# Part of the attention output layer moved between the last heads

**Trace summary.** One profiled execution on the slowest core, in us unless ns is written; L12 is line 12 of the kernel. 1 busy time (PEld: TensorE's weight loads), 2 busy tenths in 40 slices (PEclk: granted clock), 3 DMA queues, 4 the chain that ended last, 5 costly groups with the idle time before them and its releaser, 6 DMA issues.

```text
span 619.4 us, 9423 instructions
## 1 busy us (share of the span) xinstructions
PE 586.3 (95%) x3474; PEld 543.1 (88%) x3474; DVE 409.2 (66%) x776; ACT 270.2 (44%) x450; POOL 207.3 (33%) x217
## 2 busy tenths in 40 slices
PE   2799999999999999998999999999989999999996
PEld 1799999999998997776999999888879999888885
DVE  5899997677677677997877754423787333535454
ACT  3433225333345347998325645422365333524211
POOL 4138888866169983667001000000020000000013
PEclk9899999999999999999999999999989999999999
DMA  9996666689993685000546345534151444453002
GB/s 234 395 198 117 117 112 131 131 186 234 244 193 112 115 131 96 1 1 1 97 108 151 89 126 169 171 112 125 59 103 40 130 137 137 133 178 126 6 16 87
DMA packets 107932, 78.24 MB, mean 126 GB/s; under 512 B 46329, under 2 KB 101476, under 8 KB 107504
## 3 DMA queue, kind: packets, MB, share of 16 engines
q1 hardware_dynamic: 95872, 62.21, 37.7%
q0 software_dynamic: 11808, 15.42, 13.5%
q10 hardware_dynamic: 208, 0.03, 0.0%
HBM read 70.68 MB, written 6.96 MB: 125 GB/s over the span
## 4 chain that ended last, share of the span: by engine, by line
PE 79%; DVE 10%; ACT 6%; issue 2%; DMA 1%; POOL 0%; SPq 0%; DVEq 0%; ACTq 0%
PE ps L1226 24%; PE ps L1227 24%; PE ps L1228 24%; DVE b_lo L974 2%; ACT b_hi L670 2%; PE ps L1429 1%; DMA x_sb<-in_x_dram 1%; DVE stats L831 1%; DVE a_lo L871 1%; PE ps L1263 1%; PE ps L1499 1%; DVE x_sb L1140 1%; ACT tmp L663 1%; DVE b_lo L1131 1%; DVE ring_lo L827 1%
## 5 line engine op out<-in xcount | busy, mean ns | idle before, releaser
L1226 PE MATMUL ps<-a_hi,ring_hi 128*128 128x384 f32 (+1 forms) x352 | 119.2, 339 | 0.7 <-ACT idx L619 0.5
L1227 PE MATMUL ps<-a_hi,ring_lo 128*128 128x384 f32 (+1 forms) x352 | 118.4, 336 | 0.0
L1228 PE MATMUL ps<-a_lo,ring_hi 128*128 128x384 f32 (+1 forms) x352 | 118.3, 336 | 0.0
L825 DVE TENSOR_TENSOR ring_lo<-raw,ring_hi 128x1024 fp32r<-128x1024 f32 (+2 forms) x56 | 67.2, 1218 | 54.6 <-ACT ring_hi L544 54.6
L446 POOL DMA_INDIRECT cells<-rows,place x48 | 74.9, 1560 | 32.9 <-DVE rows L933 18.6
L544 ACT ACTIVATE ring_hi<-raw 128x1024 fp32r<-128x1024 f32 (+2 forms) x56 | 57.5, 1047 | 58.5 <-PE ps L1228 58.5
L827 DVE TENSOR_TENSOR ring_lo<-ps,ring_hi 128x1024 fp32r<-128x1024 f32 x56 | 67.4, 1204 | 5.8 <-ACT ring_hi L549 5.7
L818 DVE STREAM_TRANSPOSE ps<-raw 128x1024 f32<-128x1024 f32 x56 | 70.0, 1252 | 0.3
L1226 PEld LDWEIGHTS ps<-a_hi,ring_hi 128*128 128x128 f32 (+1 forms) x352 | 66.3, 188 | 1.3 <-ACT idx L619 0.6
L1228 PEld LDWEIGHTS ps<-a_lo,ring_hi 128*128 128x128 f32 (+1 forms) x352 | 66.4, 189 | 0.1
L1227 PEld LDWEIGHTS ps<-a_hi,ring_lo 128*128 128x128 f32 (+1 forms) x352 | 66.3, 188 | 0.1
(11 more groups left out here) (232 smaller groups left out, 1262.4 us busy)
## 6 DMA issues: line engine op xcount, KB each, us to landing
raw<-in_L_gnn_W_dram SPq DMA_DIRECT2D x22, 512.0 KB, 3.8
raw<-in_L_gnn_W_self_dram SPq DMA_DIRECT2D x16, 512.0 KB, 4.7
raw<-in_L_gnn_W_neigh_dram SPq DMA_DIRECT2D x16, 512.0 KB, 4.6
cells<-d_act POOLq DMA_DIRECT2D x3, 1729.5 KB, 9.5
raw<-in_L_gnn_wq_dram SPq DMA_DIRECT2D x32, 128.0 KB, 6.1
raw<-in_L_gnn_wiq_dram SPq DMA_DIRECT2D x32, 128.0 KB, 4.6
raw<-in_L_gnn_wk_dram SPq DMA_DIRECT2D x32, 128.0 KB, 2.7
raw<-in_L_gnn_wik_dram SPq DMA_DIRECT2D x32, 128.0 KB, 3.1
```

Of the source, the lines that this page charges most:

```text
L825: eng.tensor_tensor(d, r, as32(h), ALU.subtract).then_inc(w_lo, 1)
L1226: eng.matmul(out_, l[0], r[0], start=first, stop=False)
L1227: eng.matmul(out_, l[1], r[0], start=False, stop=False)
L1228: return eng.matmul(out_, l[0], r[1], start=False, stop=last)
```

**Timings so far.**

| what | value |
|---|---|
| median of 3 runs | 620.86 us (620.77 to 621.2) |
| profiled execution, its own time | 621.23 us |
| its span in the profile | 619.4 us |
| TensorE busy | 586.3 us, 95% of the span |
| VectorE busy | 409.2 us, 66% |
| ScalarE busy | 270.2 us, 44% |
| TensorE's share of the chain that ended last | 79% |

**Computes.**

```python
h = jnp.maximum(_layernorm(x, axis=-1), 0.0)
q, k, v = x @ wq.T + bq, x @ wk.T + bk, x @ wv.T + bv      # x is h here
q2 = (q @ wiq.T + biq).reshape(N, H, D).transpose(1, 0, 2)  # k2, v2 likewise
scores = jnp.einsum('hnd,hmd->hnm', q2, k2) * scale + mask[None]
attn = jax.nn.softmax(scores, axis=-1)
out = jnp.einsum('hnm,hmd->hnd', attn, v2)
out = out.transpose(1, 0, 2).reshape(N, OUT_F)
x = x + (out @ wo.T + bo)
# three more layers follow: two-step graph convolution, two neighbour means, one sparse matrix
```

**Change tried.** The first call of the output layer, `pair(6, 0)`, is taken apart. `begin_out(t, ks)` multiplies node tile `t` for the feature groups `ks`. For tiles 0 and 1 the groups of the first seven pairs of heads are placed between the turns and the `attend` calls of heads 12 to 15 (one group of tile 1 just after `attend(15)`); tile 2 and the eighth group of all three tiles come after the last head. The sums go to banks 2, 3 and 6 (`y_of`) in place of 4, 5 and 6. `turn_probs` can now do some of its three banks. Of the second pair of weight units (50 and 51), both are turned into banks 0 and 1 between the last heads: on VectorE, `flip` of 50 before `head_sum(11)`, `lo_of_unit` of 50 before `head_sum(14)`, `flip` of 51 before `head_sum(15)`; on ScalarE the high part of 50 after `probs_hi(14)`. The split of 51 follows the last pair of heads.

```diff
             return ps[:, 4 + (i * NT + t) % 4, 0:PAIR]
+
+        def y_of(i, t):
+            return ps[:, (2, 3, 6)[t], 0:PAIR] if i == 0 else pair_out(i, t)
 
...
         def _(eng):
-            def hi_of_unit(u, s, slot_free=True):
+            def hi_of_unit(u, s, slot_free=True, bank=None):
 
...
                     eng.wait_ge(turned_up, u + 1)
-                    eng.activation(ring_hi[:, s, :], flipped(s), ACT.Copy).then_inc(w_hi, 1)
+                    eng.activation(ring_hi[:, s, :], flipped(s if bank is None else bank), ACT.Copy).then_inc(w_hi, 1)
 
...
                             probs_hi(2 * g + 2)
+                        if g == H // 2 - 2:
+                            hi_of_unit(6 * KT + 2, 2, bank=0)
                     head_side(H - 1)
...
                     eng.activation(q2[0][:, H // 2 - 1, :], heads_out[(H // 2 - 1) % 2], ACT.Copy).then_inc(end_hi, 1)
+                    hi_of_unit(6 * KT + 3, 3, bank=0)
                 if L == 2:
...
                         for j in range(2):
-                            hi_of_unit(L * KT + 2 * i + 2 + j, (2 * i + 2 + j) % SLOTS)
+                            if L == 5 or i:
+                                hi_of_unit(L * KT + 2 * i + 2 + j, (2 * i + 2 + j) % SLOTS)
                         if L == 6 and i == PAIRS - 1:
...
 
-            def flip(u, s, landed_value, plain=True):
+            def flip(u, s, landed_value, plain=True, bank=None, banks_of=None):
                 if not isinstance(u, int) or u >= 2:
-                    eng.wait_ge(w_lo, u - 1)
+                    eng.wait_ge(w_lo, u - 1 if banks_of is None else banks_of + 1)
                 eng.wait_ge(landed[s], landed_value)
-                to = flipped(s).rearrange("p (k b c) -> p k b c", b=QUADS, c=QW) if plain else                     flipped(s).rearrange("p (k c b) -> p k b c", b=QUADS, c=QW)
+                to = flipped(s if bank is None else bank)
+                to = to.rearrange("p (k b c) -> p k b c", b=QUADS, c=QW) if plain \
+                    else to.rearrange("p (k c b) -> p k b c", b=QUADS, c=QW)
                 eng.transpose(to,
...
 
-            def lo_of_unit(u, s):
+            def lo_of_unit(u, s, bank=None):
                 eng.wait_ge(w_hi, u + 1)
...
                 else:
-                    eng.tensor_tensor(ring_lo[:, s, :], flipped(s), as32(ring_hi[:, s, :]),
+                    eng.tensor_tensor(ring_lo[:, s, :], flipped(s if bank is None else bank), as32(ring_hi[:, s, :]),
                                       ALU.subtract).then_inc(w_lo, 1)
...
                         row_sums(2 * g + 3)
+                        if g == H // 2 - 1:
+                            lo_of_unit(6 * KT + 2, 2, 0)
                         head_sum(2 * g)
...
                         row_sums(2 * g + 4)
+                        if g == H // 2 - 3:
+                            u = 6 * KT + 2
+                            flip(u, 2, 16 * QUADS * (u // SLOTS + 1), False, 0)
+                        if g == H // 2 - 1:
+                            u = 6 * KT + 3
+                            flip(u, 3, 16 * QUADS * (u // SLOTS + 1), False, 0, u - 1)
                         head_sum(2 * g + 1)
...
                                       as32(q2[0][:, H // 2 - 1, :]), ALU.subtract).then_inc(end_lo, 1)
+                    lo_of_unit(6 * KT + 3, 3, 0)
                 if L < 2:
...
                     for i in range(PAIRS):
+                        if L == 6 and i == 0:
+                            v = 6 * KT + 4
+                            flip(v, v % SLOTS, 16 * QUADS * (v // SLOTS + 1), False, banks_of=v - 1)
                         for j in range(2):
                             v = L * KT + 2 * i + 2 + j
-                            if L == 6 and v == 6 * KT + 2:
-                                flip(v, v % SLOTS, 16 * QUADS * (v // SLOTS + 1), False)
+                            if L == 6 and i == 0:
+                                continue
                             if v + 1 < U_W1 and v + 1 not in (6 * KT + 1, 6 * KT + 2):
...
                                     eng.wait_ge(xb_added, 16 * NT)
-                                eng.tensor_tensor(x_sb[:, t, c], pair_out(i, t), x_sb[:, t, c],
+                                eng.tensor_tensor(x_sb[:, t, c], y_of(i, t), x_sb[:, t, c],
                                                   ALU.add).then_inc(x1_ready, 1)
...
 
-            def turn_probs(h):
-                for j in range(NT):
+            def turn_probs(h, blocks=range(NT)):
+                for j in blocks:
                     if h >= 1:
...
                     tr.then_inc(pt_up, 1)
+
+            def begin_out(t, ks):
+                u, s = 6 * KT, 6 * KT % SLOTS
+                if t == 0 and ks.start == 0:
+                    eng.wait_ge(w_lo, u + 2)
+                if ks.start == 0 and t < NT - 1:
+                    eng.wait_ge(sc_read, NT * H - 1 + t)
+                for k in ks:
+                    if k < H // 2 - 1:
+                        eng.wait_ge(o_lo, k + 1)
+                    else:
+                        eng.wait_ge(end_lo, 1)
+                    mm = mm3(y_of(0, t), [b[:, k, t * P:(t + 1) * P] for b in LAYER_IN[6]],
+                             [b[:, s:s + 2, k * P:(k + 1) * P] for b in (ring_hi, ring_lo)], k == 0, k == KT - 1)
+                if ks.stop == KT:
+                    if t < NT - 1:
+                        mm.then_inc(y_up, 1)
+                    else:
+                        mm.then_inc(w_used, 2)
 
...
                 if i == 0:
-                    if L == 5:
-                        eng.wait_ge(acc_free, L * KT)
-                    else:
-                        eng.wait_ge(o_lo, H // 2 - 1)
+                    eng.wait_ge(acc_free, L * KT)
                 s = u % SLOTS
...
                     for k in range(KT):
-                        if L == 6 and i == 0 and t == 0 and k == KT - 1:
-                            eng.wait_ge(end_lo, 1)
                         mm = mm3(pair_out(i, t), [b[:, k, t * P:(t + 1) * P] for b in LAYER_IN[L]],
...
                 else:
-                    for i in range(PAIRS):
+                    for i in range(L - 5, PAIRS):
                         if L == 6 and i == PAIRS - 1:
...
                     eng.wait_ge(v_lo, PAIRS * NT)
-                    for g in range(H // 2):
+                    for g in range(H // 2 - 2):
                         turn_probs(2 * g)
...
                         score_block(g + 2, 2)
+                    most, last = range(NT - 1), range(NT - 1, NT)
+                    turn_probs(H - 4)
+                    attend(H - 5)
+                    begin_out(0, range(0, 2))
+                    turn_probs(H - 3, most)
+                    begin_out(0, range(2, 3))
+                    begin_out(1, range(0, 2))
+                    turn_probs(H - 3, last)
+                    attend(H - 4)
+                    turn_probs(H - 2, most)
+                    begin_out(0, range(3, 4))
+                    turn_probs(H - 2, last)
+                    attend(H - 3)
+                    turn_probs(H - 1, most)
+                    begin_out(0, range(4, 5))
+                    begin_out(1, range(2, 3))
+                    turn_probs(H - 1, last)
+                    begin_out(1, range(3, 4))
+                    attend(H - 2)
+                    begin_out(0, range(5, 6))
+                    begin_out(1, range(4, 6))
+                    begin_out(0, range(6, 7))
                     attend(H - 1)
+                    begin_out(1, range(6, 7))
+                    begin_out(2, range(0, 7))
+                    for t in range(NT):
+                        begin_out(t, range(7, KT))
 
```

**Forecast.** Between the last heads TensorE waits for VectorE; after them TensorE is the limit. Filling 2.98 us of waits, less 1.0 us given back, gains about 2.0 us: 618.9 us, range 617.7 to 620.4 us.

**After the run.** Run time stayed within half a per cent, down by 0.47%.

| | before | after |
|---|---|---|
| device time, median | 621.03 us (6 runs) | 618.06 us (617.71 to 619.13, 6 runs) |
| ratio to before | 1 | 0.9953, 95% interval 0.9942 to 0.9964 |
| span in the profile | 619.4 us | 616.3 us |
| start of the turn of head 12 to the end of the third pair | 41.04 us | 37.83 us |

The kernel became 0.47% faster, 2.9 us by the ratio. The last row of the table is the stretch that holds the whole change, from the first transpose of head 12's turn to the first transpose that TensorE does behind the third pair of the output layer. It is 3.21 us shorter. Behind it both spans last 296.8 us more (619.4 - 322.63 and 616.3 - 319.52), so the gain lies in the stretch and reaches the end.

A forecast was written before the change was run, and what follows sets the result against it.

The forecast's parts named there:

- That the gain reaches the end: Output layer behind the last head: three pairs, 8.73 us each without holes, so a gain here should reach the end.
- The size of the empty time: TensorE between the last heads: 2.98 us stood empty; 4.7 us of moved matmuls should close it, gaining at most 2.98 us.
- four waits: TensorE waiting for VectorE from head 13 on: 0.51, 0.51, 0.52 and 1.44 us, together 2.98 us.
- What is given back: Among the last heads and at the second pair: three things together take back 1.0 us of the gain.
- its three terms: VectorE's added turns and subtraction, TensorE's switches, and the second pair's earlier start close behind unit 51's split; together 1.0 us.
- the first term: TensorE's empty time between the last heads, 2.98 us, from which 1.0 us was taken off.
- The subtraction ahead of the sum: VectorE, directly ahead of the sum freeing bank 7 for the last attend: a part of its 1.20 us shows.
- The way to the other side: Last heads: 3.7 us of added VectorE work lengthens their chain fully, eats all 2.98 us, 621.6 us; no separate chance given.

**Why the prediction was right, and which term was too small.**

**The cause.** TensorE stood waiting for VectorE between the last heads, and the change put matmuls of the output layer that were ready into those waits. The stretch that holds the whole change runs from the turn of head 12 (the first transpose of its probabilities on TensorE) to the end of the third pair (the third call of the output layer). The kernel before took 41.04 us for it and the changed one 37.83 us, 3.21 us less; the whole kernel went from 621.03 to 618.06 us. That the filled waits are the cause is shown from two sides. With the second pair's weights turned early but all output matmuls left behind the last head, the kernel was 2.6 us slower than before; in its trace the stretch took 2.69 us more, and with the 1.37 us that follow a fall of TensorE's clock taken off, it was still 1.3 us longer. With only one of the two node tiles moved among the heads it was 1.1 us faster, some two fifths of the 2.9 us that the ratio of the whole change gives, and waits of 0.78 and 1.32 us were left on TensorE.

**That the gain reaches the end: right.** The prediction said that the pairs behind the heads run on TensorE without holes and carry a gain through. They do: from the start of the second pair to the end of the third took 305.35 to 322.63 = 17.28 us before and 302.14 to 319.52 = 17.38 us after.

**The size of the empty time: too small.** The prediction took the idle times listed for four waits, 2.98 us, as the most that could be gained; the stretch became 3.21 us shorter, with VectorE's added work paid for. The run with the output matmuls moved and the weights' turns left behind the heads shows what could be filled: its first pair ended 4.16 us earlier, counted from the turn of head 12. An idle time in the profile counts from the modelled end of the last matmul, 0.34 us behind its start, but matmuls that follow each other in the attend (the product of a head's probabilities with its values) start 0.17 us apart. From the starts, the four waits took 0.84, 0.84, 0.86 and 1.77 us; less 0.17 us each, the spacing that a matmul takes anyway, 3.63 us stood open, not 2.98. The fifth wait, listed with 0.23 us and left out of the sum, belongs to them too: attend(12) started 1.43 us behind the turn ahead of it, where attend(13) and attend(14), listed without a wait, took 1.07 and 1.12 us, so some 0.3 us more. The eighth group of features, moved from the end of the first tile to the end of the pair, took away another hole of 0.1 us (298.98 to 299.35 us before, 0.37 us over two spacings of 0.12). The page "TensorE: Matmul & The Clock Gate" of the Trainium skill, in the section "Step-by-step: what each phase is for", has it that the drain of one matmul overlaps the fill of the next; the trace is in line with that, 0.34 us records at 0.17 us spacing. The Trainium skill's "Perfetto Trace Analysis", section "Tensor Engine Instruction (MATMUL, LD_WEIGHTS)", says that the end in the profile is estimated.

**What is given back: near in size, in part by luck.** The prediction took off 1.0 us for three things together: VectorE's work among the heads, TensorE's switches between kinds of matmul, and the split of the second pair's weights (the subtraction that gives their low part). The second pair started 20.45 us behind the turn of head 12; with the turns left behind the heads the first pair was done at 19.60 us. VectorE's early work thus cost 0.85 us, and 4.16 - 0.85 = 3.3 us is what the whole change kept. By the starts on TensorE it shows in three places: 0.43 us ahead of the last attend, behind the subtraction (0.55 us where 0.12 is usual); 0.31 us ahead of attend(12), behind the first early turn, which the prediction did not place there (0.56 us where the run without it has 0.25); and 0.17 us ahead of the second pair, behind the last split. The switches are not in the 0.85 us: the run that gives 4.16 us has them as well, and no run measures them alone. So the 1.0 us is close to 0.85 us, which is the price of two of its three terms. The prediction's sum was 2.98 - 1.0 = 2.0 us; what was measured is 4.16 - 0.85 = 3.3 us, so nearly all of the difference lies in the first term.

**The subtraction ahead of the sum: seen, but worth nothing.** The prediction named the 1.2 us subtraction that stands ahead of the sum for the last attend. It does hold the sum back by about half a microsecond, and the last attend waits 0.27 us by the list. Moved behind the sum, the wait went away and another of 0.25 us appeared ahead of the second pair; the stretch stayed at 37.85 us. In the whole change VectorE's split of the last early unit ends at 302.09 us and the second pair starts at 302.14 us, 0.17 us later than TensorE's own spacing would have it; so the last split is the limit there by a little, and time won ahead of it on TensorE is lost again.

**The way to the other side: real, but only a third of its size and mostly covered.** The prediction's rival was that 3.7 us of added VectorE work lengthens the chain of the heads in full. With the weights turned early and no matmuls moved, the last attend came 1.3 us later, 15.15 against 13.83 us behind the turn of head 12, and not 3.7 us; the kernel was slower. In the whole change TensorE has other work during that delay, and what is left of it lies within the 0.85 us above.

**What the early turns are for.** They gain nothing alone, but without them the kernel with the moved matmuls was 2.8 us slower than before: TensorE ended the first pair early and then stood 5.64 us for the second pair's weights, so that the second pair started 1.6 us later than before, and worked at the lower clock behind that wait.

**What to carry to other kernels.**

Work that is ready can fill an engine's waits, and the gain is the waits filled, as far as the next operands are ready at the new, earlier end: move their preparation as well, or the wait comes back in one piece. Size a wait of TensorE from the start of the matmul before it to the start of the one behind it, less the usual spacing, not from the listed idle time alone. Two halves of a change can each cost time alone and gain it together, as here. A delay in a feeding engine costs little while the bound engine has other work placed there.

**What was not expected of the hardware.**

A single wait on TensorE can cost more than its length. With the second pair's weights turned early and no matmuls moved, TensorE waited 2.28 us ahead of the last attend, having been busy for 10.51 of the 15.7 us up to the end of that wait, and the granted clock was 0.51 for the next 3.3 us (1.2 of 2.4 GHz): attend matmuls stood 0.32 us apart in place of 0.17. From the last attend to the end of the third pair it took 28.58 us where the kernel before took 27.21. The kernel before waited 1.44 us at the same place, and the clock stayed at 1.00. With the matmuls moved and the weights turned behind the last head, the clock fell to 0.58 in the last microsecond of a wait of 5.64 us and stayed at 0.50 for 5.9 us of matmuls, some 2.7 us lost. Whether every execution of these two kernels has it is open. One execution of each was traced, and it was the longest: 625.85 us of twelve from 621.69 us on, and 625.47 us of six from 623.52 us on. The mean granted clock of the whole execution was 0.985 in the first of these, and 0.993 and 0.994 in the two shortest of its twelve, 621.69 and 621.78 us; so the fall may be missing there, but no trace shows it.
